# Cross-attention and quantised FFN on one core: the hardware loop over steps 8 to 15 is written out as straight code

## The diff under test

`run_steps` now calls each engine's `body` for all 22 steps with a step number that is a constant of the program; no `Fori`, no step with `looped` set. Every count and every address is a constant of its instruction. In `wait_loaded` the clause that gathers the outstanding loads in step 7 goes: each load is waited for at the first step that reads it.

```diff
 def run_steps(eng, body, hold=None):
 
-    for s in range(LOOP_FROM):
-        body(Step(0, s, False))
-    with eng.Fori(0, (LOOP_TO - LOOP_FROM) // 2) as it:
-        held = {}
-        turn = [Step(it, LOOP_FROM + u, True, held) for u in range(2)]
-        if hold:
-            for st in turn:
-                hold(st)
-        for st in turn:
-            body(st)
-    for s in range(LOOP_TO, STEPS):
+    for s in range(STEPS):
         body(Step(0, s, False))
...
             if not st.looped:
                 b = st.s - stage
                 for n, (lo, hi) in enumerate(LOADS):
-                    if lo == b or (st.s == LOOP_FROM - 1 and lo > b):
+                    if lo == b:
                         eng.wait_ge(loaded[n], 16)
```

## The program it belongs to

```
x = x + xattn(layernorm(x), ctx, pos, Wq, Wkv, Wout, bout)   # 32 heads of 8, axial rope, softmax
x = x + ffn(layernorm(x), W1, b1, W2, b2, s_act1, s_act2)    # 4-bit fake quantisation, relu
```

## The kernel as it stood

| | |
|---|---|
| median of 3 runs | 283.37 us |
| range of the runs | 283.13 to 285.38 us |
| span of the profiled execution | 282.8 us |
| instructions counted in the profile (without waits, registers, DMA issues) | 8646 |

### Profiler output for the unedited kernel

How to read it: one execution, slowest core, us unless ns; L and a number is a source line. 1 busy time by engine, 2 the same in 40 slices (tenths; PEclk the granted TensorE clock), 3 DMA queues, 4 the chain that set the end, 5 groups by cost and what they waited for, 6 DMA issues and landing times.

```text
span 282.8 us, 8646 instructions
## 1 busy us (share of the span) xinstructions
PE 238.8 (84%) x2786; PEld 188.6 (67%) x2786; DVE 220.5 (78%) x569; ACT 196.5 (69%) x440; POOL 128.4 (45%) x265
## 2 busy tenths in 40 slices
PE   0045759699999999999999999999999999999563
PEld 0044648478787878787878777777787867666441
DVE  2979967779889888988898889888989788874431
ACT  3203426576796969696969696969696988878513
POOL 7726395335736353635363535354545370420010
PEclk9997697999999999999999999999999999999755
DMA  7931212621212131213121312131212111200101
GB/s 181 328 116 35 50 37 49 188 52 41 48 42 51 41 86 41 51 41 85 38 48 38 85 38 48 38 85 38 48 38 78 41 41 42 76 3 5 37 0 37
DMA packets 31786, 17.39 MB, mean 61 GB/s; under 512 B 6545, under 2 KB 31377, under 8 KB 31761
## 3 DMA queue, kind: packets, MB, share of 16 engines
q1 hardware_dynamic: 29696, 17.06, 24.1%
q10 hardware_dynamic: 2064, 0.02, 0.4%
HBM read 6.31 MB, written 2.10 MB: 30 GB/s over the span
## 4 chain that ended last, share of the span: by engine, by line
PE 64%; DVE 12%; issue 10%; POOL 6%; ACT 6%; DMA 2%; ACTq 0%; DVEq 0%; POOLq 0%
PE ps_misc L962 36%; PE ps_av L962 10%; PE ps_max L962 10%; PE ps_exp L962 8%; DVE red L681 2%; ACT h_i L622 2%; DMA q_diag<-mxT 2%; DVE xT_lo L770 2%; POOL v_strip L490 1%; DVE xn L858 1%; ACT xT_hi L557 1%; ACT xqT L611 1%; ACT q_rows L568 1%; DVE by_sin L792 1%; DVE by_cos L787 1%
## 5 line engine op out<-in xcount | busy, mean ns | idle before, releaser
L801 DVE TENSOR_REDUCE mx<-ps_max 128x4 f32<-128x512 f32 x128 | 86.5, 684 | 22.7 <-PE ps_max L962 21.2
L593 ACT ACTIVATE expo<-ps_exp 128x512 f32<-128x512 f32 x128 | 78.7, 617 | 16.4 <-PE ps_exp L962 15.2
L962 PE MATMUL ps_exp<-q_diag,k_stack 128*128 128x512 f32 x128 | 59.6, 468 | 1.8 <-DMA q_diag<-mxT 1.8
L962 PE MATMUL ps_max<-k_stack,q_diag 96*128 96x128 bf16 (+1 forms) x512 | 52.6, 225 | 1.8 <-DVE mx L801 1.5
L622 ACT ACTIVATE h_i<-ps_misc,b1q,relu_scale 128x128 int16<-128x128 f32 x128 | 49.2, 497 | 2.5 <-PE ps_misc L962 2.5
L962 PEld LDWEIGHTS ps_max<-k_stack,q_diag 96*128 96x128 bf16 (+1 forms) x512 | 35.0, 99 | 17.0 <-issue 13.7
L962 PE MATMUL ps_av<-expo,v_strip 128*32 128x128 f32 x1024 | 41.0, 279 | 0.0
L490 POOL TENSOR_TENSOR v_strip<-v_comp,zeros 128x32 f32<-128x32 f32 x128 | 28.2, 260 | 23.5 <-PE ps_av L962 23.5
L962 PEld LDWEIGHTS ps_av<-expo,v_strip 128*32 128x32 f32 x1024 | 24.1, 109 | 9.4 <-issue 3.3
L473 POOL TENSOR_TENSOR q_rows<-rot,q_rows 128x256 f32<-128x256 f32 x16 | 12.1, 753 | 38.8 <-ACT q_rows L568 38.8
L962 PEld LDWEIGHTS ps_exp<-q_diag,k_stack 128*128 128x128 f32 x128 | 24.4, 191 | 2.6 <-DMA q_diag<-mxT 2.0
(11 more groups left out here) (123 smaller groups left out, 502.4 us busy)
## 6 DMA issues: line engine op xcount, KB each, us to landing
q_diag<-q_comp SPq DMA_DIRECT2D x128, 64.0 KB, 2.1
w<-in_L_ffn_W_dram SPq DMA_DIRECT2D x2, 1024.0 KB, 8.3
out_dram<-y SPq DMA_DIRECT2D x8, 256.0 KB, 2.2
c_in<-in_ctx_dram SPq DMA_DIRECT2D x16, 64.0 KB, 2.0
x_all<-in_x_dram SPq DMA_DIRECT2D x1, 1024.0 KB, 6.0
x_all<-in_x_dram SPq DMA_DIRECT2D x1, 512.0 KB, 6.0
q_diag<-mxT SPq DMA_DIRECT2D x32, 8.0 KB, 1.8
x_all<-in_x_dram SPq DMA_DIRECT2D x2, 128.0 KB, 2.6
```

Source lines behind the costliest of these rows:

```text
L593: act.activation(expo[:, g % EXPO, :], ps_exp[g % 2][:, :], ACT.Exp, scale=SCALE).then_inc(exp_done, 1)
L801: dve.tensor_reduce(out=mx[:, r, 4 * g:4 * g + 4], in_=ps_max[g % 2][:, :].rearrange("p (h k) -> p h k", h=4), axis=AX.X, op=ALU.max).then ...
L962: return pe.matmul(out, lhsT, rhs, start=start, stop=stop, skip_group_check=True, **kw)
```

## Forecast, written ahead of the run

PE was taken to set the pace in full steps, the others having 2 us of slack. Taking the loop's 2.67 us in steps 8 to 15 from 283.37 gave 280.7 us, range 279.6 to 282.8.

## On the chip

Faster: a run takes 1.2% less time than it did.

Written out, the kernel takes 280.54 us in the median of 4 runs (280.45 to 280.98) against 284.38 us of before, measured beside it; the ratio is 0.9876, with a 95% interval of 0.9827 to 0.9925. Timed again in more runs (11 of the changed kernel, median 281.86 us; 34 of before, 283.82 us) the ratio was 0.9923 (0.989 to 0.9955). The ratios leave out runs over 1.5% above the fastest of their kernel; medians and ranges hold all runs. The profiled execution itself took 280.51 us, 1.8 us more than its span.

A forecast was written before the change was run, and what follows sets the result against it.

The forecast's parts named there:

- The sum: Whole kernel: 283.37 us less 2.67 us for the loop in steps 8 to 15 gives 280.7 us; chance 0.70.
- main term: Steps 8 to 15: 114.43 us in the loop against eight written-out steps at 13.97 us, 111.76; 2.67 us come back.
- Branch and registers: Loop steps: PE's branches explain most of the odd steps' extra (some 0.20 us), register work the even steps' 0.43 us.
- The engine: Chain at each step's start, PE transpose, ACT xT_hi, DVE xT_lo, PE projection: 1.69 us looped, 1.44 written out, 0.25 lost.
- smaller pieces: Even steps' other 0.18 us: register work at the copy of xqT and PE's own waits, not separated.
- The span: Profiled span, 282.8 us before, 0.57 us below the median; distance kept, so a span near 280.1 us was expected.
- The loads of x and SP: Waits for x moved from step 7 to steps 8 and 12, and SP's DMA address work: both costed at nothing.
- Rival (a): Even loop steps are slow for another reason, say a PE-ACT beat; only 0.9 us comes back, 282.4 us; chance 0.10.
- Rival (b): Three later turns fetch 9 PE code blocks unhidden, up to 1.3 us each: 286.6 to 292.4 us; chance 0.06.
- Rival (c): Steps 8 to 15: straight code also closes PE's last 0.11 us gap, 0.9 us more, 279.8 us; chance 0.08.
- Rival (d): Nothing comes back, as engines settle into another beat or the drain absorbs the gain: 283.4 us; chance 0.06.
- The threshold of 1%: Whole time: faster by over 1% (under 280.54 us) chance 0.42, within 1% 0.53, slower by over 1% 0.05.

The follow-up runs named there:

- second profiles: Both kernels profiled again with no edit: steps 8 to 15 take 114.38 us in the kernel before and 111.74 us in the changed one.

## Review

### Why the prediction was right, and where not

- **The sum.** The main term, 2.67 us for steps 8 to 15, taken from the two written-out steps 7 and 16 as the measure of straight code, came out as 2.67 and, in the second profiles, 2.64 us. That is the mechanism forecast, and it held. That the forecast of 280.7 us lies so near the measured 280.54 is partly luck: the runs of before beside it had a median of 284.38, not 283.37, and the filling came out shorter, so that 3.84 us went between the medians and not 2.67. In the longer series it was 1.96 us, and the changed kernel's median was 281.86.
- **Branch and registers.** The mechanism was right, the split was not. I gave the odd steps' excess to the branch and the even steps' to register work. The branches cost some 0.2 us in the steps that they open too, which I had put to registers, 1.1 us in all; the register work costs 1.5 us, of which 0.6 us in step 8, and it is in the odd steps too: the copy xT_hi starts 0.07 us late there, and 14.03 us is left of 14.17 without any branch.
- **The engine.** The prediction named the copy xT_hi on ACT as one chain and put the rest, 0.18 us of each even step, to PE and ACT together, unseparated. It turned out that more than half of the loop's cost is ACT's. Of the 0.25 us by which that chain was long in step 10, 0.17 are the copy xT_hi's and the rest is DVE's, whose copy xT_lo starts later. Of the smaller pieces that I named, the copy of xqT was not tried by itself, and PE's 0.74 us was measured but not located.
- **The span.** I kept 0.57 us between span and median, for want of the profiled execution's own time. In the changed kernel this distance is 1.8 us, and the span was 278.7, not 280.1. The span of 282.8 us was a long one: by their spans, the 34 runs of before have a median of 282.0.
- **The loads of x and SP** cost nothing, as said: step 8 and 12, which now wait for the loads, take 13.97 us like the others; SP's part was not tried apart from DVE's and POOL's, but the delay of DVE's xT_lo is as large as what the three cost together.
- **Rival (a)**, that even steps are slow by themselves: refuted, 13.97 us in all of them. **Rival (b)**, fetching: refuted, 11 blocks on q8 in 111.76 us at no cost. **Rival (c)**, that PE closes its last gap and the steps fall under 13.97 us: did not occur, PE's busy time stays 0.11 us below the step. **Rival (d)**: refuted for the steps; in the filling there is a scatter of some 3 us, larger than the gain, which no run here ties to the change.
- **The threshold of 1%.** The two comparisons gave 1.2% and 0.8%; both intervals hold the 0.94% that 2.67 us are of 283.37. That the first lies over 1% and the second under it is the filling's scatter.

### What to carry to other kernels

To price a loop in a software pipeline, look for a full step in written-out code before or behind it: its length against those inside is the whole cost, branch, registers and all, and here it was right to 0.01 us per step. It gives the whole and not its parts: my split by engine and by branch needed runs, and came out otherwise. Where a loop has to stay and counts are worked out in registers, put the wait that ends last directly at the instruction and the others before it: two swapped lines on an engine that was idle a sixth of the time gave back 1.1 of 2.65 us in the looped steps and took 0.05 us in each of two written-out ones. That order in all of the engine's waits cost 0.36 us in a step of straight code, so it is to be tried for each form. When a program's total scatters more than a change is worth, compare the stretch that the change touches.

### What the runs showed of the hardware

- Fetching code in a straight line cost nothing here: 18 instruction packets came in while eight steps ran at 13.97 us each. Once a loop of two steps had run through it fetched nothing more.
- The first use of register work behind a late wait costs extra, once. With ACT's waits in the old order and registers on all engines, step 8 takes 14.56 or 14.57 us, 0.35 us over the next even step of the kernel with registers and no branches. About half of that shows with ACT alone in the loop (14.40 against 14.22 us). With the two waits of copy_xT swapped hardly any is left: step 8 takes 14.05 us against step 10's 14.04 with the loop on ACT alone, 14.18 against 14.25 with the loop on all engines. In the trace of the kernel before, step 8, the register instruction takes 49 ns instead of 35, but the copy starts 0.37 us after the start of that instruction, where it is some 0.08 in step 9 and 0.17 in step 10. What fills this gap no row shows.
- A taken compare-and-branch on PE shows as 0.21 to 0.24 us, on ACT as 0.05 us; by the difference between two kernels the three taken ones cost 1.1 us together on five engines, some 0.35 us each.
